# Second sequence's attention: softmax sums from pair sums of exponentials added on VectorE

## The chip, the cores and the metric

The kernel runs on all 8 cores of one Trainium2 chip. Each core works on its own two sequences of 2048 tokens out of 16, with no exchange between cores. The metric is the device time in microseconds of the slowest core for one execution.

## What is computed

One transformer layer on `x` of shape (16, 2048, 1024) in float32, cut to what matters here:

```python
def _L0_attn_ref(x, w_qkv, b_qkv, a_q, b_q, a_v, b_v, w_proj, b_proj):
    ...
    q = q + jnp.einsum('bhnr,rd->bhnd', jnp.einsum('bhnd,dr->bhnr', q, a_q), b_q) * LORA_SCALE
    v = v + jnp.einsum('bhnr,rd->bhnd', jnp.einsum('bhnd,dr->bhnr', v, a_v), b_v) * LORA_SCALE
    attn = jax.nn.softmax(jnp.einsum('bhnd,bhmd->bhnm', q, k) * ATTN_SCALE, axis=-1)
    out = jnp.einsum('bhnm,bhmd->bhnd', attn, v)
    out = out.transpose(0, 2, 1, 3).reshape(Bb, Nn, Cc)
    return out @ w_proj + b_proj
...
x = x + _L0_attn_ref(_layernorm(x, axis=-1), ...)
x = x + _L0_ffn_ref(_layernorm(x, axis=-1), ...)
```

There are 16 heads of 64. The feed-forward part quantizes activations per row and weights to three levels, and is a gated network of width 4096. The softmax denominator of a query is the sum of the exponentials over all 2048 keys.

## The kernel before

Every engine has its own written-out program, and semaphores order them: `mark(instruction, name, key)` counts a signal up, and `e.wait_ge(*at(name, key))` waits for it. Each core does its two sequences (`s` = 0, 1) one after the other. An instruction queue is strictly in order, so what stands behind a waiting instruction waits too.

Attention of a sequence has 32 windows (`w`) of 16 steps (`kt`), 512 steps (`n`) in all. A window is one pair of heads (`j = w // 4`) and 512 queries (`qw = w % 4`); a step is 128 keys. For a step:

- TensorE (`scores`) makes the scores of both heads of the pair, two matmuls of 64 rows, in one of two pairs of PSUM banks.
- ScalarE takes the exponential of both at once (128 x 1024) into a bf16 tile `exps`.
- TensorE (`pv`) multiplies the exponentials with the values, two matmuls of 64 columns into bank 4 or 5, and then with a block of ones (`oneb`), two more into bank 6. Bank 6 so holds the denominators at the end of the window, the signal `den`.

TensorE's program goes by pairs of steps: `scores(n)`, two matmuls of the projection that makes q and k of the next head pair (`qk_part`, into bank 7; windows 0 to 27 have it), `scores(n + 1)`, `pv(n - 2)`, `pv(n - 1)`. Eight matmuls of `qk_part` make a tile, so one is complete every 8 steps; VectorE evicts it with the bias (`qk_evict`, line 668, signal `qke`), and `qk_part` of the next tile waits for that. In windows 29 (from step 8) to 31 there is instead one unit of eight matmuls of the output projection in each pair of steps (`proj`, line 1234; 20 units, `x` = 0 to 19), also into bank 7. VectorE evicts each unit onto the residual rows `xr` (`pj_evict`, line 917, signal `pres`), and the next unit waits for it. GpSimd adds the bias to later rows of `xr` (`bias_add`, line 519) and issues the stores.

At the start of a window VectorE finishes the one before: `norm_den` transposes bank 6 into `dsb` (line 723, signal `dcp`, for which the first ones matmul of the new window waits), `norm_rec` takes the reciprocal (line 729), `norm_spread` transposes it back (line 736), and `norm_out` multiplies bank 4 or 5 with it into `o_fm` (line 743, signal `onm`).

In windows 30 and 31 VectorE also does the second layer norm and quantization of the first rows (`ln2_dve`), in four groups of 8 steps: at step 3 of a group statistics (line 932), at step 5 the normalization (line 937), the row's maximum (line 939) and four small operations, at step 7 two passes of 1024 elements (lines 951 and 955). ScalarE takes a logarithm and an exponential for it at step 4.

In the first sequence VectorE does other work besides (folding and ternary weights), and nothing of the change touches it.

Of the kernel before, what the change touches and what calls it, by code (L numbers as in the profile page):

```python
# [7 lines left out]
BF16 = mybir.dt.bfloat16  # L8
# [70 lines left out]
def build_once(cfg, known):  # L79
# [3 lines left out]
    NST = NWIN * KT  # L83
# [25 lines left out]
    def sb(name, shape, dtype, offset):  # L109
        size = int(np.prod(shape[1:])) * mybir.dt.size(dtype)  # L110
        assert SB_BASE + offset + size <= SB_TOP, (name, offset + size)
        return nc.alloc_sbuf_tensor_at(name, list(shape), dtype, offset=SB_BASE + offset)
# [25 lines left out]

    exps = sb("exps", [128, 4, 2, 512], BF16, HK)
    silu = sb("silu", [128, 2, 512], F32, HK)  # L140
    hqt = sb("hqt", [128, 2, 512], F32, HK + 4096)
# [48 lines left out]
    def cl(i, n=1):  # L190
# [8 lines left out]
        setup lodp fmm fold stat rstd xn tr xcp vmm vev qkm qke  # L199
        sc ex den dcp rec spr onm wred wsum wmean wtn  # L200
        pj bpa pres st2 rs2 xn2 qc xq xi xtr xt gsc
# [21 lines left out]
    def units(w):  # L223

        return [i for i, n in enumerate(SUM_AT + TERN_AT) if n // KT == w]

    def x2_tile(s, ti):
# [301 lines left out]
    def act(e):  # L529
        e.wait_ge(*at("setup", "eps"))  # L530
        for s in range(BL):
            if s == 0:
                ln1_act(e, s)
            for n in range(NST):
                w, kt = divmod(n, KT)
                e.wait_ge(*at("sc", s, n))
                mark(e.activation(exps[:, n % 4, :, :], PS[:, 2 * (n % 2):2 * (n % 2) + 2, :], AF.Exp,  # L537
                                  scale=ASCALE), "ex", s, n)
                if w in (NWIN - 2, NWIN - 1):

                    ln2_act(e, s, 0, (w - NWIN + 2) * KT + kt, 8, 4)
                if n - 1 in XT0_AT:
                    xt_copy(e, s, 0, XT0_AT.index(n - 1), 4)
# [96 lines left out]
    def dve(e):  # L640
# [14 lines left out]
        for s in range(BL):  # L655
# [61 lines left out]
            def norm_den(w):  # L717

                if w >= 0:
                    e.wait_ge(*at("den", s, w))  # L720
                    if w >= 1:
                        e.wait_ge(*at("spr", s, w - 1))
                    mark(e.transpose(dsb[:, 0, :], PS[:, 6, :]), "dcp", s, w)  # L723
# [44 lines left out]
            def wmean():  # L768
# [7 lines left out]
                mark(e.reciprocal(cl(c_wr, 3), cl(c_wm, 3)), "wmean", "r")  # L776

            for w in range(NWIN):
                j, qw = divmod(w, 4)
                for kt in range(KT):  # L780
                    n = w * KT + kt
                    if kt == 0:
                        if qw > 0 and j + 1 < NP:
# [14 lines left out]
                        if pj_of(n + 2):  # L798
                            pj_evict(s, e, *pj_of(n + 2), 7)
                    if kt == 8 and j + 1 < NP:  # L800
                        qk_evict(j + 1, 2 * qw, 7)
                        if s == 0 and w in FOLD:
                            fold_round(w, 1)
# [5 lines left out]
                    if s == 0 and (n - 5 if kt == 8 else n) in TERN_AT and kt != 3:  # L809
                        wtern(TERN_AT.index(n - 5 if kt == 8 else n), True)  # L810
                    if kt not in (1, 3) and pj_of(n - 1):
                        pj_evict(s, e, *pj_of(n - 1), 7)
# [186 lines left out]
    def pe(e):  # L999
# [8 lines left out]
        for s in range(BL):  # L1008
# [74 lines left out]
            def pv(n):  # L1083
# [5 lines left out]
                for a in range(2):  # L1089
                    e.matmul(PS[64 * a:64 * a + 64, 4 + w % 2, :], v_tm[:, kt, j * 128 + a * 64:j * 128 + a * 64 + 64],  # L1090
                             exps[:, n % 4, a, :], start=kt == 0, stop=kt == KT - 1)
                if kt == 0 and w >= 1:
# [4 lines left out]
                if kt == KT - 1:  # L1097
                    mark(m, "den", s, w)

            def scores(n):  # L1100
# [16 lines left out]
            for n in range(0, NST, 2):  # L1117
# [34 lines left out]
                if n >= 2:  # L1152
                    pv(n - 2)
                    pv(n - 1)
            pv(NST - 2)
            pv(NST - 1)
            for g in range(NG):
                for n in range(32):
# [210 lines left out]
```

## Time and profile before

| what | us |
|---|---|
| median of 3 runs | 2867.38 (2866.81 to 2867.51) |
| the profiled execution, its own time | 2869.12 |
| the span of its slowest core, core 7 | 2867.6 |
| spans of the eight cores | 2859.3 to 2867.6 |
| attention of the second sequence in the span | 1547.5 to 2131.3 |

The span is from a core's first to its last instruction. Engines in the rows: PE is TensorE's matmuls, DVE is VectorE, ACT is ScalarE, POOL is GpSimd. Times of instructions are from the span's start. The granted TensorE clock of the eight cores is 0.994 to 0.997 of full speed on the mean over the span.

### The profile page before, as it was taken

To read this page: it belongs to the slowest core of one execution; us is meant where nothing else is said; L and a number is where in the kernel's file an instruction comes from. 1 tells how busy PE (TensorE), PEld (TensorE's weight loads), DVE (VectorE), ACT (ScalarE), POOL (GpSimd) and SP (SyncE) were. 2 spreads that over 40 slices of the span, in tenths; PEclk is the share of its full clock that TensorE was granted. 3 is DMA by queue.
4 is the path that set the end of the run, shared out by engine and by line. 5 is a ranking of instruction groups with operands and counts; after the bars stand their busy time and mean duration, and the time that the engine had idled before them with its cause. 6 is when DMAs were issued, how large, how long until landed. Compare 5 with 4: busy or idle time off the path is not lost.

```text
span 2867.6 us, 46337 instructions; the slowest of 8 cores (2859.3 to 2867.6 us)
## 1 busy us (share of the span) xinstructions
PE 2770.1 (97%) x15957; PEld 1143.8 (40%) x15957; DVE 1487.4 (52%) x2431; ACT 1547.3 (54%) x1793; POOL 170.5 (6%) x178
## 2 busy tenths in 40 slices
PE   5999999998999999999999999999999999999998
PEld 2333333333444444444443333333334444444443
DVE  5577766764877637255553222222276572753541
ACT  2388888895544414133323888888853251431330
POOL 0000011113111000000000000000130100000000
PEclk9999999999999999999999999999999999999999
DMA  7487776547563333342550000000262333232233
GB/s 185 131 273 250 246 217 184 180 144 199 176 221 121 118 110 106 116 103 82 182 171 8 8 8 8 9 8 1 67 191 96 113 107 127 89 109 97 97 94 112
DMA packets 97662, 348.85 MB, mean 122 GB/s; under 512 B 10144, under 2 KB 14240, under 8 KB 82848
## 3 DMA queue, kind: packets, MB, share of 16 engines
q1 hardware_dynamic: 74944, 282.44, 31.2%
q0 software_dynamic: 22496, 63.45, 8.1%
q8 instruction: 140, 2.29, 0.3%
q14 instruction: 82, 0.67, 0.1%
HBM read 308.10 MB, written 50.33 MB: 125 GB/s over the span
## 4 chain that ended last, share of the span: by engine, by line
PE 86%; DVE 5%; DMA 4%; issue 3%; ACT 2%; POOL 0%; DVEq 0%; SPq 0%; POOLq 0%; ACTq 0%
PE ps_all L1173 28%; PE ps_all L1296 15%; PE ps_all L1112 10%; PE ps_all L1026 9%; PE ps_all L1090 8%; PE ps_all L1095 7%; PE ps_all L1019 3%; PE ps_all L1270 2%; PE ps_all L1234 2%; DMA s_x<-xr 1%; DMA wv<-w_v 1%; DMA xr<-x 1%; ACT exps L537 1%; DVE wst L764 1%; DVE wtmp L766 1%
## 5 line engine op out<-in xcount | busy, mean ns | idle before, releaser
L537 ACT ACTIVATE exps<-ps_all 128x1024 bf16<-128x1024 f32 x1024 | 1004.4, 1023 | 265.6 <-PE ps_all L1112 260.1
L1173 PE MATMUL ps_all<-gus,xi_fm 128*128 128x512 fp8e4 x4096 | 918.1, 379 | 5.9 <-DVE hbuf L832 5.9
L556 ACT ACTIVATE silu<-ps_all,col 128x512 f32<-128x512 f32 x256 | 176.5, 689 | 759.4 <-PE ps_all L1173 759.1
L1173 PEld LDWEIGHTS ps_all<-gus,xi_fm 128*128 128x128 bf16 x4096 | 391.4, 98 | 446.4 <-issue 10.2
L1296 PE MATMUL ps_all<-ds,hi_fm 128*128 128x512 fp8e4 x2048 | 452.1, 380 | 3.2 <-DVE hi_fm L987 3.2
L1112 PE MATMUL ps_all<-qk 64*128 64x512 bf16 x2048 | 400.0, 387 | 8.8 <-ACT exps L537 5.3
L1090 PE MATMUL ps_all<-exps,v_tm 128*64 128x512 bf16 x2048 | 404.4, 392 | 0.0
L1095 PE MATMUL ps_all<-exps,oneb 128*64 128x512 bf16 x2048 | 392.1, 379 | 0.0
L1026 PE MATMUL ps_all<-xn_fm,wqk 128*128 128x512 bf16 x1024 | 295.5, 384 | 6.0 <-DVE qk L668 6.0
L1296 PEld LDWEIGHTS ps_all<-ds,hi_fm 128*128 128x128 bf16 x2048 | 198.3, 98 | 234.6 <-issue 6.7
L668 DVE TENSOR_SCALAR qk<-ps_all,bqkc 128x512 bf16<-128x512 f32 x128 | 95.8, 749 | 351.6 <-PE ps_all L1026 351.3
L1112 PEld LDWEIGHTS ps_all<-qk 64*128 64x128 bf16 x2048 | 99.0, 93 | 424.7 <-issue 422.9
L636 ACT ACTIVATE hqt<-hbuf,col 128x512 f32<-128x512 bf16 x256 | 203.3, 806 | 68.4 <-DVE hq L975 68.4
L832 DVE SCALAR_TENSOR_TENSOR hbuf<-ps_all,col,silu 128x512 bf16<-128x512 f32 x256 | 191.5, 748 | 87.8 <-ACT silu L556 86.2
L987 DVE COPY hi_fm<-ps_all 128x512 bf16<-128x512 bf16 x256 | 107.7, 421 | 209.2 <-PE ps_all L1270 209.0
L1090 PEld LDWEIGHTS ps_all<-exps,v_tm 128*64 128x64 bf16 x2048 | 114.2, 108 | 169.1 <-issue 116.9
L837 DVE TENSOR_REDUCE col<-hbuf 128x1 f32<-128x512 bf16 x256 | 174.3, 681 | 8.3 <-DVE hbuf L832 0.9
L995 DVE SCALAR_TENSOR_TENSOR xd<-ps_all,col,xd 128x512 f32<-128x512 f32 x64 | 43.6, 743 | 248.8 <-PE ps_all L1296 248.8
L1095 PEld LDWEIGHTS ps_all<-exps,oneb 128*64 128x64 bf16 x2048 | 115.8, 110 | 52.6 <-issue 0.2
L1234 PE MATMUL ps_all<-wp,o_fm 128*128 128x512 bf16 x512 | 119.4, 383 | 14.7 <-DVE xr L917 11.6
L1019 PE MATMUL ps_all<-wv,xn_fm 128*128 128x512 bf16 x512 | 117.1, 387 | 16.4 <-DMA wv<-w_v 16.4
L723 DVE STREAM_TRANSPOSE dsb<-ps_all 128x512 f32<-128x512 f32 x64 | 45.9, 717 | 143.7 <-PE ps_all L1095 143.6
(98 smaller groups left out, 1680.5 us busy)
## 6 DMA issues: line engine op xcount, KB each, us to landing
wst<-w_ffn SPq DMA_DIRECT2D x83, 1024.0 KB, 7.6
gus<-s_g SPq DMA_DIRECT2D x64, 512.0 KB, 3.9
gus<-s_u SPq DMA_DIRECT2D x64, 512.0 KB, 4.9
ds<-s_d SPq DMA_DIRECT2D x128, 256.0 KB, 3.0
xs<-x SPq DMA_DIRECT2D x32, 512.0 KB, 5.6
xr<-x SPq DMA_DIRECT2D x32, 512.0 KB, 5.2
s_x<-xr POOLq DMA_DIRECT2D x32, 512.0 KB, 5.3
rl<-s_x SPq DMA_DIRECT2D x32, 512.0 KB, 4.7
```

The lines of the kernel that those rows point to most:

```text
L537: mark(e.activation(exps[:, n % 4, :, :], PS[:, 2 * (n % 2):2 * (n % 2) + 2, :], AF.Exp, scale=ASCALE), "ex", s, n)
L556: mark(e.activation(silu[:, n % 2, :], PS[:, 2 * (n % 2), :], AF.Silu, scale=cl(c_gs + (g % 2) * GT + k)), "si", s, g, n)
L636: mark(e.activation(hqt[:, b % 2, :], hbuf[:, g % 2, k, fw * 512:(fw + 1) * 512], AF.Identity, scale=cl(c_hs + (g % 2) * GT + k), bias=cl( ...
L832: mark(e.scalar_tensor_tensor(hk, PS[:, 2 * (n % 2) + 1, :], cl(c_us + (g % 2) * GT + k), silu[:, n % 2, :], ALU.mult, ALU.mult), "h", s, ...
L1019: m = e.matmul(PS[:, v_bank(s, i) + h, :], xn1_fm[:, cc, i * 128:(i + 1) * 128], wv[:, cc, h * 512:(h + 1) * 512], start=cc == 0, stop=cc ...
L1026: m = e.matmul(PS[:, bank, :], wqk[:, j % 2, t, cc * 128:(cc + 1) * 128], xn1_fm[:, cc, w * 512:(w + 1) * 512], start=cc == 0, stop=cc == ...
L1090: e.matmul(PS[64 * a:64 * a + 64, 4 + w % 2, :], v_tm[:, kt, j * 128 + a * 64:j * 128 + a * 64 + 64], exps[:, n % 4, a, :], start=kt == 0, ...
L1095: m = e.matmul(PS[64 * a:64 * a + 64, 6, :], oneb[:, 0:64], exps[:, n % 4, a, :], start=kt == 0, stop=kt == KT - 1)
L1112: m = e.matmul(PS[:, 2 * (n % 2) + a, :], qk[hs_, j % 2, 1, kt * 128:(kt + 1) * 128], qk[hs_, j % 2, 0, qw * 512:(qw + 1) * 512], start=Tr ...
L1173: m = e.matmul(PS[:, 2 * (n % 2) + u, :], xi_fm[:, g % 2, cc, k * 128:(k + 1) * 128], gus[:, fw % 2, u, cc * 512:(cc + 1) * 512], start=cc ...
L1234: m = e.matmul(PS[:, bank, :], o_fm[:, cc, ti * 128:(ti + 1) * 128], wp[:, cc, h * 512:(h + 1) * 512], start=cc == 0, stop=cc == CC - 1)
L1296: m = e.matmul(PS[:, 4 * hh + k, :], src[:, fi, k * 128:(k + 1) * 128], ds[:, c % 4, x, :], start=fi == 0, stop=fi == 31)
```

## The change

For the second sequence alone (`s > 0`):

- The exponentials go to six tiles of their own (`exps1`, step `n` to tile `n % 6`) instead of four.
- After each odd step VectorE adds the two exponential tiles of a pair of steps, bf16 in and out, 128 x 1024 (`pair_add`, signal `add`), into one of two tiles `pairs`.
- The ones matmuls leave `pv`. The new function `ones(m)` multiplies the pair sum `m` with `oneb`, two matmuls for two steps, behind the `pv` of the pair of steps that follows.
- VectorE's order changes. The eviction of q and k moves from steps 8 and 0 to steps 7 and 15, ahead of that step's addition. A projection's eviction stands ahead of its step's addition. `norm_den` and `norm_rec` move from step 0 to step 3, behind the addition; `norm_spread` and `norm_out` to step 5, behind the addition.
- ScalarE waits for `add` before it reuses a tile.

```diff
+    exps1 = sb("exps1", [128, 6, 2, 512], BF16, Cb + 16384)
+    pairs = sb("pairs", [128, 2, 2, 512], BF16, Cb + 28672)
...
+                if s > 0 and n >= 6 and n % 2 == 0:
+                    e.wait_ge(*at("add", s, (n - 6) // 2))
...
-                    e.wait_ge(*at("den", s, w))
+                    e.wait_ge(*(at("den", s, w) if s == 0 else at("onp", s, w * KT // 2 + KT // 2 - 1)))
...
+            def pair_add(m):
+
+                e.wait_ge(*at("ex", s, 2 * m + 1))
+                if m >= 2:
+                    e.wait_ge(*at("onp", s, m - 2))
+                mark(e.tensor_tensor(pairs[:, m % 2, :, :], ex_tile(s, 2 * m), ex_tile(s, 2 * m + 1), ALU.add),
+                     "add", s, m)
...
-                    if kt == 0:
+                    if s > 0 and kt % 8 == 7 and j + 1 < NP:
+                        qk_evict(j + 1, 2 * qw + kt // 8, 7)
+                    if s > 0 and kt % 2 == 1:
+                        if pj_of(n - 1):
+                            pj_evict(s, e, *pj_of(n - 1), 7)
+                        pair_add(n // 2)
+                    if s > 0 and kt == 3:
+                        norm_den(w - 1)
+                        norm_rec(w - 1)
+                    elif s > 0 and kt == 5:
+                        norm_spread(w - 1)
+                        norm_out(w - 1)
+                    elif s == 0 and kt == 0:
...
+                if s > 0:
+                    return
...
+            def ones(m):
+
+                w, x = divmod(m, KT // 2)
+                if x == 0 and w >= 1:
+                    e.wait_ge(*at("dcp", s, w - 1))
+                e.wait_ge(*at("add", s, m))
+                for a in range(2):
+                    i = e.matmul(PS[64 * a:64 * a + 64, 6, :], oneb[:, 0:64],
+                                 pairs[:, m % 2, a, :], start=x == 0, stop=x == KT // 2 - 1)
+                mark(i, "onp", s, m)
...
+                if s > 0 and n >= 4:
+                    ones(n // 2 - 2)
             pv(NST - 2)
             pv(NST - 1)
+            if s > 0:
+                ones(NST // 2 - 2)
+                ones(NST // 2 - 1)
```

First place: TensorE, one pair of steps in windows 0 to 27 of the second sequence, the pair in which the first ones matmul of a window stands. `exps_61` is the new tile `exps1` in these rows. Before:

```order
L1112 MATMUL ps_all<-qk 128x512 [waits ex]
L1112 MATMUL ps_all<-qk 128x512
L1026 MATMUL ps_all<-xn_fm,wqk 128x512 x2
L1112 MATMUL ps_all<-qk 128x512 [waits ex]
L1112 MATMUL ps_all<-qk 128x512
L1090 MATMUL ps_all<-exps,v_tm 64x512 [waits ex,onm]
L1090 MATMUL ps_all<-exps,v_tm 64x512
L1095 MATMUL ps_all<-exps,oneb 64x512 [waits dcp]
L1095 MATMUL ps_all<-exps,oneb 64x512
L1090 MATMUL ps_all<-exps,v_tm 64x512 [waits ex]
L1090 MATMUL ps_all<-exps,v_tm 64x512
```

Now, at steps 4 and 5 of a window:

```order
L1153 MATMUL ps_all<-qk 128x512 [waits ex]
L1153 MATMUL ps_all<-qk 128x512
L1054 MATMUL ps_all<-xn_fm,wqk 128x512 x2
L1153 MATMUL ps_all<-qk 128x512 [waits ex]
L1153 MATMUL ps_all<-qk 128x512
L1118 MATMUL ps_all<-exps_61,v_tm 64x512 [waits ex]
L1118 MATMUL ps_all<-exps_61,v_tm 64x512
L1118 MATMUL ps_all<-exps_61,v_tm 64x512 [waits ex]
L1118 MATMUL ps_all<-exps_61,v_tm 64x512
L1137 MATMUL ps_all<-pairs,oneb 64x512 [waits dcp,add]
L1137 MATMUL ps_all<-pairs,oneb 64x512
```

The wait for `dcp` moved from the pair of steps 2 and 3 to that of steps 4 and 5, and one of two ones products is gone.

Second place: VectorE, one whole window of the same windows. Before:

```order
L723 STREAM_TRANSPOSE dsb<-ps_all 128x512 [waits den,spr]
L729 RECIPROCAL dsb<-dsb 128x16 [waits dcp]
L736 STREAM_TRANSPOSE dsb<-dsb 128x512 [waits rec,onm]
L743 TENSOR_TENSOR o_fm<-ps_all,dsb 128x512 [waits spr]
L668 TENSOR_SCALAR qk<-ps_all,bqkc 128x512 [waits qkm] x2
```

Now, from the first addition behind the eviction at step 15 of the window before:

```order
L791 TENSOR_TENSOR pairs<-exps_61 128x1024 [waits ex,onp] x3
L731 STREAM_TRANSPOSE dsb<-ps_all 128x512 [waits onp,spr]
L737 RECIPROCAL dsb<-dsb 128x16 [waits dcp]
L791 TENSOR_TENSOR pairs<-exps_61 128x1024 [waits ex,onp]
L744 STREAM_TRANSPOSE dsb<-dsb 128x512 [waits rec,onm]
L751 TENSOR_TENSOR o_fm<-ps_all,dsb 128x512 [waits spr]
L676 TENSOR_SCALAR qk<-ps_all,bqkc 128x512 [waits qkm]
L791 TENSOR_TENSOR pairs<-exps_61 128x1024 [waits ex,onp] x4
L676 TENSOR_SCALAR qk<-ps_all,bqkc 128x512 [waits qkm]
```

The eviction at step 7 now stands behind an addition that waits for ScalarE's exponential of step 5, and behind the transpose and the product of the norm; before it had VectorE to itself.

Third place: VectorE in window 30, from the projection's eviction at step 3 to the one at step 7. Before (the norm of the window's start stands further up):

```order
L932 BN_STATS col<-rl_83 128x6 [waits rl_in0]
L932 BN_STATS col<-rl_83 128x6
L934 BN_AGGR col<-col 128x2 [waits st2]
L917 TENSOR_TENSOR xr<-ps_all,xr 128x512 [waits pj,bpa]
L937 TENSOR_SCALAR rl_83<-rl_83,col 128x1024 [waits rs2]
L939 TENSOR_REDUCE col<-rl_83 128x1 [waits xn2]
```

Now:

```order
L791 TENSOR_TENSOR pairs<-exps_61 128x1024 [waits ex,onp]
L731 STREAM_TRANSPOSE dsb<-ps_all 128x512 [waits onp,spr]
L737 RECIPROCAL dsb<-dsb 128x16 [waits dcp]
L960 BN_STATS col<-rl_85 128x6 [waits rl_in0]
L960 BN_STATS col<-rl_85 128x6
L962 BN_AGGR col<-col 128x2 [waits st2]
L945 TENSOR_TENSOR xr<-ps_all,xr 128x512 [waits pj,bpa]
L791 TENSOR_TENSOR pairs<-exps_61 128x1024 [waits ex,onp]
L744 STREAM_TRANSPOSE dsb<-dsb 128x512 [waits rec,onm]
L751 TENSOR_TENSOR o_fm<-ps_all,dsb 128x512 [waits spr]
L965 TENSOR_SCALAR rl_85<-rl_85,col 128x1024 [waits rs2]
L967 TENSOR_REDUCE col<-rl_85 128x1 [waits xn2]
```

The additions and the two halves of the norm now share the gaps between projection evictions with the layer norm.

## Rows read from the trace of the kernel before

**Rows 1.** Stretches: us; busy us (instructions) per engine, granted clock, DMA share, GB/s.

```profile
1700.00:1800.00 100.00, 100.00 (x648) 31.09 (x648) 23.25 (x36) 89.83 (x94) 0.53 (x1) 1.00 0.03 6
...
2060.00:2130.00 70.00, 66.06 (x399) 25.16 (x399) 45.95 (x70) 42.21 (x49) 25.69 (x17) 1.00 0.70 196
```

**Rows 2.** Timeline, TensorE's matmuls: start, us, line, operation, count, idle and releaser.

```profile
1822.21 0.39 PE L1112 MATMUL ps_all<-qk 64*128 64x512 bf16 x2
1822.54 0.60 PE L1026 MATMUL ps_all<-xn_fm,wqk 128*128 128x512 bf16 x2
1823.07 0.39 PE L1112 MATMUL ps_all<-qk 64*128 64x512 bf16 x2
1823.39 0.41 PE L1090 MATMUL ps_all<-exps,v_tm 128*64 128x512 bf16 x2
1823.63 0.38 PE L1095 MATMUL ps_all<-exps,oneb 128*64 128x512 bf16 x2
1823.85 0.38 PE L1090 MATMUL ps_all<-exps,v_tm 128*64 128x512 bf16 x2
1824.06 0.38 PE L1095 MATMUL ps_all<-exps,oneb 128*64 128x512 bf16 x2
1824.38 0.39 PE L1112 MATMUL ps_all<-qk 64*128 64x512 bf16 x2
...
1826.23 0.38 PE L1095 MATMUL ps_all<-exps,oneb 128*64 128x512 bf16 x2
```

**Rows 3.** Timeline, ScalarE, windows with and without q and k projection.

```profile
1822.70 1.94 ACT L537 ACTIVATE exps<-ps_all 128x1024 bf16<-128x1024 f32 x2 [0.23 <-PE ps_all L1112]
...
2032.87 24.34 ACT L537 ACTIVATE exps<-ps_all 128x1024 bf16<-128x1024 f32 x25 [0.23 <-PE ps_all L1112]
```

**Rows 4.** Timeline, VectorE, an eviction and a window's norm.

```profile
1823.25 0.75 DVE L668 TENSOR_SCALAR qk<-ps_all,bqkc 128x512 bf16<-128x512 f32 x1 [7.92 <-PE ps_all L1026]
1826.80 0.72 DVE L723 STREAM_TRANSPOSE dsb<-ps_all 128x512 f32<-128x512 f32 x1 [2.79 <-PE ps_all L1095]
1827.62 0.26 DVE L729 RECIPROCAL dsb<-dsb 128x16 f32<-128x16 f32 x1
1828.05 0.71 DVE L736 STREAM_TRANSPOSE dsb<-dsb 128x512 f32<-128x512 f32 x1 [0.17 <-DVE dsb L729]
1828.86 0.69 DVE L743 TENSOR_TENSOR o_fm<-ps_all,dsb 128x512 bf16<-128x512 f32 x1
```

**Rows 5.** Timeline, VectorE in windows 30 and 31, layer norm and projection evictions.

```profile
2076.52 1.28 DVE L932 BATCH_NORM_STATS2 col<-rl 128x6 f32<-128x512 f32 x2
...
2079.47 1.34 DVE L937 TENSOR_SCALAR rl<-rl,col 128x1024 f32<-128x1024 f32 x1
2080.91 1.22 DVE L939 TENSOR_REDUCE col<-rl 128x1 f32<-128x1024 f32 x1
...
2084.26 3.44 DVE L955 TENSOR_SCALAR xis<-rl 128x1024 bf16<-128x1024 f32 x1
2087.62 0.68 DVE L917 TENSOR_TENSOR xr<-ps_all,xr 128x512 f32<-128x512 f32 x1
```

**Rows 6.** All instructions of line 955: duration ns min/median/max.

```profile
L955 DVE TENSOR_SCALAR xis<-rl x32: 693/694/5730, 673.5 to 2534.3; 128x1024 bf16<-128x1024 f32 x32
```

**Rows 7.** Timeline, TensorE in windows 30 and 31, around one projection unit.

```profile
2086.84 0.39 PE L1112 MATMUL ps_all<-qk 64*128 64x512 bf16 x2
2088.44 1.89 PE L1234 MATMUL ps_all<-wp,o_fm 128*128 128x512 bf16 x8 [1.21 <-DVE xr L917]
2090.26 0.39 PE L1112 MATMUL ps_all<-qk 64*128 64x512 bf16 x2
```

**Rows 8.** Timeline, GpSimd in window 30.

```profile
2084.78 2.36 POOL L519 TENSOR_TENSOR xr<-xr,bpb 128x1024 f32<-128x1024 f32 x1
```

**Rows 9.** Timeline, the last exponential and the first feed-forward matmul.

```profile
2129.55 1.02 ACT L537 ACTIVATE exps<-ps_all 128x1024 bf16<-128x1024 f32 x1 [0.60 <-PE ps_all L1112]
...
2131.27 0.39 PE L1173 MATMUL ps_all<-gus,xi_fm 128*128 128x512 fp8e4 x1
```

More of the change, by code:

```diff
@@ L199, in build_once @@
         setup lodp fmm fold stat rstd xn tr xcp vmm vev qkm qke
-        sc ex den dcp rec spr onm wred wsum wmean wtn
+        sc ex add onp den dcp rec spr onm wred wsum wmean wtn
         pj bpa pres st2 rs2 xn2 qc xq xi xtr xt gsc
@@ L225, in units, with ex_tile @@
         return [i for i, n in enumerate(SUM_AT + TERN_AT) if n // KT == w]
+    def ex_tile(s, n):
+        return exps[:, n % 4] if s == 0 else exps1[:, n % 6]
     def x2_tile(s, ti):
@@ L536, in act @@
                 e.wait_ge(*at("sc", s, n))
-                mark(e.activation(exps[:, n % 4, :, :], PS[:, 2 * (n % 2):2 * (n % 2) + 2, :], AF.Exp,
+                if s > 0 and n >= 6 and n % 2 == 0:
+                    e.wait_ge(*at("add", s, (n - 6) // 2))
+                mark(e.activation(ex_tile(s, n), PS[:, 2 * (n % 2):2 * (n % 2) + 2, :], AF.Exp,
                                   scale=ASCALE), "ex", s, n)
@@ L799, in dve @@
                             pj_evict(s, e, *pj_of(n + 2), 7)
-                    if kt == 8 and j + 1 < NP:
+                    if s == 0 and kt == 8 and j + 1 < NP:
                         qk_evict(j + 1, 2 * qw, 7)
@@ L810, in dve @@
                         wtern(TERN_AT.index(n - 5 if kt == 8 else n), True)
-                    if kt not in (1, 3) and pj_of(n - 1):
+                    if s == 0 and kt not in (1, 3) and pj_of(n - 1):
                         pj_evict(s, e, *pj_of(n - 1), 7)
@@ L1090, in pv @@
                     e.matmul(PS[64 * a:64 * a + 64, 4 + w % 2, :], v_tm[:, kt, j * 128 + a * 64:j * 128 + a * 64 + 64],
-                             exps[:, n % 4, a, :], start=kt == 0, stop=kt == KT - 1)
+                             ex_tile(s, n)[:, a, :], start=kt == 0, stop=kt == KT - 1)
+                if s > 0:
+                    return
                 if kt == 0 and w >= 1:
```

## The prediction

> **What bounds the kernel now.** I read the table of stretches first, to see which engine is full where. In the attention of the second sequence TensorE is busy 100 of 100 us, ScalarE 89.8 and VectorE 23.3, at full granted clock; in windows 30 and 31 TensorE is busy 66.06 of 70 us, VectorE 45.95 [rows 1]. So windows 0 to 27 are bound by TensorE's instruction stream, and what counts there is what a pair of steps costs it. Then the timeline of TensorE: a pair begins at 1822.21 and the next at 1824.38, 2.17 us. The scores start at 0 and 0.86, the q and k projection at 0.33, the four products behind at 1.18, 1.42, 1.64 and 1.85 [rows 2]. The durations of 0.38 overlap; the cost is the distance of starts, about 0.215 us for a product of two matmuls. Then ScalarE: in this stretch it starts 0.49 us behind the scores, takes 1.94 us for two exponentials and waits 0.23. From window 28 on, with no projection, 25 run without a gap in 24.34 us: 24 distances of 0.97, so 1.94 a pair [rows 3]. So ScalarE is only 0.2 us a pair from being the bound.
>
> **The ones matmuls.** 512 products of two matmuls become 256. A pair saves one distance, 0.215 us, and becomes 2.17 - 0.215 = 1.95 us. ScalarE's 1.94 fits just under it; its own floor is lower still, since the second exponential of a pair ends 1.94 after the first begins and each alone takes 1.02: a start distance of 0.92, so 1.84 a pair [rows 3, 9]. A window of eight pairs saves 1.72 us if nothing waits; 28 windows 48 us.
>
> **The addition.** No row shows a bf16 addition with both inputs in SBUF. Its nearest rows have the same 128 x 1024 elements: 0.69 us for line 955, SBUF to SBUF with bf16 out [rows 6], and 1.22 us for the reduction of line 939 [rows 5]. I take 0.69, since all three tiles are bf16 and dense, and keep 1.22 for a rival; nothing suggests less than 0.6. The Trainium skill, page "VectorE: DVE Perf Modes", section on the perf-mode tier table, has `tensor_tensor` on bf16 in SBUF at two elements a cycle, 1224 ns for 2048, from which 1024 would be an estimated 0.69. Eight additions are 5.5 us of a window of 17, where VectorE has idle time enough: their sum costs nothing. What they cost is by whom they stand.
>
> **One window by hand.** Let 0 be the start of the scores of step 4. Latencies: VectorE to TensorE 0.14 (line 917 ends at 2088.30, the projection starts at 2088.44 [rows 5, 7]); TensorE to VectorE 0.19 (1826.61 to 1826.80 [rows 2, 4]); an independent VectorE instruction starts 0.08 before its predecessor's end (2087.62 against 2087.70 [rows 5]), a dependent one 0.10 after it (1827.52 to 1827.62 [rows 4]). ScalarE to VectorE I take as 0.10.
> - The exponential of step 3 ends at 0.49 + 1.94 - 1.95 = 0.48. Addition 0.58 to 1.27, behind it the transpose 1.19 to 1.91. The first ones product of the window wants to start at 1.64 and waits for it until 2.05: **stall 0.41**. Before, the transpose ended at 1827.52 [rows 4], 0.97 into a pair in which the ones product waiting for it is due at 1.42.
> - Steps 6 and 7 so begin at 1.95 + 0.41 = 2.36. The addition of step 5 needs the first of the two `pairs` tiles back: the ones product ends at 2.43, so 2.62 to 3.31. Then the transpose back 3.23 to 3.94, the product 4.04 to 4.73, and only then the eviction of q and k, 4.65 to 5.40 (0.75, 0.71, 0.69 and 0.75 [rows 4]). TensorE may go on at 5.54 and wants to at 2.36 + 1.95 + 0.33 = 4.64: **stall 0.90**. The scores of step 9 stand behind it, so ScalarE idles too and nothing is caught up.
> - At step 15 there is no norm: the addition of step 13 ends at 1.27 of its pair, the eviction at about 1.95, and TensorE wants it at 2.28: no stall.
>
> A window so costs 17.33 - 1.72 + 1.31 = 16.92 us. Windows 1 to 27 gain 27 x 0.41 = 11.1 us, window 0, which has no norm, 1.6. In window 28 and half of 29 TensorE has slack, and I count 0.5 for the shorter way from one exponential to the next scores. If the eviction were not behind the norm, the 0.90 would be worth 24 us more.
>
> **Windows 29.5 to 31.** A pair here has eight projection matmuls: 2.17 - 0.86 + 2.15 = 3.46 us, where 2.15 is 0.33 and the 1.82 from 2088.44 to 2090.26 [rows 2, 7]. 20 pairs save 20 x 0.215 = 4.3. The eviction starts some 2.05 after its unit, ends 0.69 later and frees bank 7 at 2.9, against 3.24 wanted: it may be 0.35 late. The addition starts about 1.4 behind an eviction, as it waits for the exponential of step n + 1. Before the next eviction is due 1.8 us are left, and 1.2 of it after the addition. Into that gap go:
> - step 3: the denominators' transpose and reciprocal (about 1.1) and statistics and their end (1.5) [rows 4, 5]: 1.3 late, stall 0.9. ScalarE's exponential of step 5 waits for these statistics too, so the next addition is about 1 us late;
> - step 5: transpose and product (1.4), then line 937 (0.8 unheld), line 939 (1.22) and the small ones (0.8): with that 1 us late the eviction is 3.8 late, stall 3.4;
> - step 7: two passes, of which line 955 took 3.44 instead of 0.69 while GpSimd ran its bias addition [rows 5, 6, 8]: stall 2.1.
>
> The second group of a window has no norm: 4.0 of stall in window 30, 0 in window 31, where the end comes first. Both windows: 6.4 + 4.0 + 6.0, with 0.5 in window 29 some 17 us. Before, it was 70 - 66.06 = 3.9 [rows 1]. Sum: -4.3 + 17 - 3.9 = +8.8.
>
> **The end.** The last exponential ends at 2130.57, and the feed-forward part starts 0.7 later [rows 9]. Now an addition of 0.69, a latency and a ones product stand between: +0.5 if VectorE is free, +1.6 if it is behind. I take 1. Six tiles make ScalarE's new wait harmless: the addition it needs was due four exponentials earlier. First sequence, feed-forward part and all DMAs stay as they are.
>
> **Sum.** -1.6 - 11.1 - 0.5 + 8.8 + 1.0 = -3.4 us on the profiled 2869.12, so 2865.7; from the median, 1.7 lower, 2864. A measurement of this kernel tells about 0.2%, 5.7 us, from no change.
>
> **Rivals.**
> - *The stalls are smaller* (addition starts earlier, or VectorE's chain is tighter). For it: a chain of six instructions in which 0.1 each is half the stall. Against it: each duration is from a row. With half of both stalls, 27 x 0.65 = 18 us more: 2846. With none the full 48 and 4: about 2815.
> - *The addition goes at 1.22.* First stall 0.94, second 1.4, and the eviction at step 15 misses by 0.35: 2.7 against 1.72 saved, so +1.0 a window, 27 us; with some 12 more in the last windows and 1.6 + 11.1 not gained, 2915. It decides from about 0.9 us on.
> - *Additions and GpSimd's bias additions exclude each other.* Line 955 shows such a hold, by 2.75 us [rows 5, 6, 8]. Eight bias additions of 2.36 us fall into the last windows, each right behind an eviction, just where an addition ends. An eviction has 1.2 + 0.35 = 1.55 to spare behind an addition in a plain pair and nothing in the pairs with the layer norm: a hold of 2.36 costs 0.8 in the first and all of it in the second. With four to eight met, +3 to +13, so 2867 to 2877, slower from six on. The Trainium skill, page "SBUF — State Buffer", section "Who interferes with whom", has a VectorE instruction with two SBUF inputs contending with a GpSimd instruction that reads SBUF. By that rule each addition that starts within a bias addition waits for its end. No row shows it for an addition, line 955 being a one-input pass.
> - *ScalarE takes over as the bound.* Its 24 distances of 0.97 a step leave 0.01 a pair. If they don't shrink to 0.92, any slip costs; with 0.05 a pair on 224 pairs +11: 2875.
>
> **How the numbers follow.** The balance as summed, -10 to +4: 0.45, of which over half (0.26) lies within 5.7 of the median before. Smaller stalls 0.20 (with the full saving 0.05 of it). Addition at 1.22: 0.07. Exclusion: 0.20. ScalarE: 0.08. Faster: 0.20 and 0.18 of the first: 0.38. No change: 0.26 of the first, 0.10 of the exclusion and 0.02 of ScalarE: 0.38. Slower: 0.24. The range, 2846 to 2883, reaches from the half stalls to the exclusion and ScalarE with a window's slip of 0.3 us more; outside it stay the full saving and the addition at 1.22. The forecast's own range is 2857 to 2868.
>
> **What would show it.** Right, if VectorE's additions take 0.69, a window 16.9 instead of 17.33, and TensorE waits once a window about 0.4 at a ones product and about 0.9 at the q and k projection, on VectorE each time, and stands still for some 17 us in windows 30 and 31. The pair outside the stalls should be 1.95. It is wrong if ScalarE runs without gaps in windows 1 to 27, if additions last longer than 0.7 there, or if the waits at the projection evictions in the last windows stay near 4 us.

## The result, and the profile after

| | before | after |
|---|---|---|
| median, us | 2867.38 (2864.81 to 2869.3) | 2893.15 |
| the same without disturbed executions | 2867.38 | 2884.21 |
| ratio after to before | | 1.0067, 95% interval 1.0046 to 1.0087 |
| attention of the second sequence, median of eight cores | 581.6 | 598.0 |
| of it window 0 | 16.88 | 15.25 |
| windows 1 to 27, each | 17.33 | 17.14 |
| windows 28, 29, 30 | 15.5, 21.6, 29.0 | 17.5, 23.0, 40.1 |
| window 31 and the end | 30.6 | 40.0 |
| from the end of that attention to the end of the span | 735.9 | 736.9 |

The change made the kernel slower, by 0.67%; I had forecast a gain of 3.4 us and a range that ends at 2883. A window's time is the distance from its first scores matmul to that of the next; the columns are medians of eight cores, so their parts don't add up exactly. In two of the five executions after the change, and in some of most kernels, the cores of one die ran at a lower clock, so ratios and all medians below are of the others, and the stretches of the run e4 are those of the undisturbed cores 0 to 3. The profiled execution is the one of 2893.15; its slowest core also took some 7 us more than the median core behind attention.

The stretches of the kernel after, its slowest core 5 (busy us and instructions of each engine, granted clock, DMA share, GB/s):

```profile
1700.00:1800.00 100.00, 92.47 (x562) 26.37 (x562) 53.11 (x83) 90.83 (x94) 0.53 (x1) 1.00 0.03 7
2060.00:2130.00 70.00, 51.92 (x264) 17.29 (x262) 53.48 (x69) 31.55 (x36) 21.89 (x14) 0.93 0.52 166
```

Against [rows 1] (core 7 of the kernel before, so the second stretch is not at quite the same place in the work): in windows 0 to 27 TensorE now has gaps, and VectorE went from 23.25 to 53.11 us. In the late windows TensorE fell from 66.06 to 51.92 busy us of 70, and its clock is no longer full.

One window by hand, as [rows 2, 4] showed it before. VectorE of core 5 (start, duration, line, operation, count, idle before and its releaser):

```profile
1826.16 0.69 DVE L791 TENSOR_TENSOR pairs<-exps 128x1024 bf16<-128x1024 bf16 x1 [1.37 <-ACT exps L545]
1826.77 0.71 DVE L731 STREAM_TRANSPOSE dsb<-ps_all 128x512 f32<-128x512 f32 x1
1827.93 0.26 DVE L737 RECIPROCAL dsb<-dsb 128x16 f32<-128x16 f32 x1 [0.46 <-DVE dsb L731]
1828.24 0.69 DVE L791 TENSOR_TENSOR pairs<-exps 128x1024 bf16<-128x1024 bf16 x1
1828.85 0.70 DVE L744 STREAM_TRANSPOSE dsb<-dsb 128x512 f32<-128x512 f32 x1
1829.66 0.69 DVE L751 TENSOR_TENSOR o_fm<-ps_all,dsb 128x512 bf16<-128x512 f32 x1
1830.27 0.74 DVE L676 TENSOR_SCALAR qk<-ps_all,bqkc 128x512 bf16<-128x512 f32 x1
```

TensorE of the same core and window:

```profile
1823.50 0.39 PE L1153 MATMUL ps_all<-qk 64*128 64x512 bf16 x2
...
1825.13 0.38 PE L1137 MATMUL ps_all<-pairs,oneb 128*64 128x512 bf16 x2
1825.45 0.39 PE L1153 MATMUL ps_all<-qk 64*128 64x512 bf16 x2
...
1827.73 0.41 PE L1137 MATMUL ps_all<-pairs,oneb 128*64 128x512 bf16 x2 [0.47 <-DVE dsb L731]
...
1831.15 0.59 PE L1054 MATMUL ps_all<-xn_fm,wqk 128*128 128x512 bf16 x2 [0.75 <-DVE qk L676]
```

The plain pair is 1825.45 - 1823.50 = 1.95 us, as forecast, and the addition takes 0.69. The ones product stands 1.63 behind the start of its pair in the plain pair, and comes 2.28 behind it in the pair with the transpose: a stall of 0.65. The q and k projection wants to start at 1830.34, 0.32 behind its scores at 1830.02, and starts at 1831.15: 0.81. TensorE's waits of core 5 between 1700 and 1900 (us in total, times, longest), some twelve windows:

```profile
PE ps_all L1054 <- DVE qk L676: 9.0, 12, 0.7
PE ps_all L1137 <- DVE dsb L731: 5.9, 12, 0.6
```

The late windows, on core 7. First GpSimd, which issues a store of rows (line 531) and right behind it adds the bias to others (line 525):

```profile
2055.76 0.75 POOL L531 DMA_DIRECT2D s_x<-xr  x1 [23.99 <-DVE xr L945]
2056.53 2.36 POOL L525 TENSOR_TENSOR xr<-xr,bpb 128x1024 f32<-128x1024 f32 x1
...
2071.25 0.72 POOL L531 DMA_DIRECT2D s_x<-xr  x1 [4.60 <-DVE xr L945]
2072.00 2.36 POOL L525 TENSOR_TENSOR xr<-xr,bpb 128x1024 f32<-128x1024 f32 x1
```

VectorE of core 7 beside it:

```profile
2056.28 3.17 DVE L791 TENSOR_TENSOR pairs<-exps 128x1024 bf16<-128x1024 bf16 x1 [1.12 <-ACT exps L545]
2059.37 0.68 DVE L945 TENSOR_TENSOR xr<-ps_all,xr 128x512 f32<-128x512 f32 x1
...
2071.46 3.45 DVE L791 TENSOR_TENSOR pairs<-exps 128x1024 bf16<-128x1024 bf16 x1 [0.75 <-ACT exps L545]
2074.84 0.70 DVE L731 STREAM_TRANSPOSE dsb<-ps_all 128x512 f32<-128x512 f32 x1
2075.64 0.26 DVE L737 RECIPROCAL dsb<-dsb 128x16 f32<-128x16 f32 x1
2075.81 1.22 DVE L960 BATCH_NORM_STATS2 col<-rl 128x6 f32<-128x512 f32 x2
2077.14 0.21 DVE L962 BATCH_NORM_AGGREGATE col<-col 128x2 f32<-128x12 f32 x1
2077.31 0.69 DVE L945 TENSOR_TENSOR xr<-ps_all,xr 128x512 f32<-128x512 f32 x1
```

An addition that takes 0.69 elsewhere takes 3.17 and 3.45 here and ends 0.56 and 0.55 us behind the bias addition beside it. That is the hold of [rows 5, 8], now on an addition with an eviction or the norm queued behind it. A core has six or seven of these between windows 28 and 31, which take 12.4 to 15.0 us more than unheld ones would. Passes of the layer norm are held too, as in the kernel before; here one of line 983 on core 7, beside a bias addition of 2086.06 to 2088.41:

```profile
2085.99 2.98 DVE L983 TENSOR_SCALAR xis<-rl 128x1024 bf16<-128x1024 f32 x1
```

On seven cores three passes of line 983 are held, 6.8 us in all; on core 4 it is two of them and one of line 979, 7.3 us. In the kernel before the layer norm's passes were held for 4.8 to 8.9 us. TensorE of core 7 behind the addition of 2071.46, and its waits from 2025 to 2145:

```profile
2075.79 0.41 PE L1137 MATMUL ps_all<-pairs,oneb 128*64 128x512 bf16 x2 [1.83 <-DVE dsb L731]
2076.13 0.39 PE L1153 MATMUL ps_all<-qk 64*128 64x512 bf16 x2
2078.15 3.57 PE L1280 MATMUL ps_all<-wp,o_fm 128*128 128x512 bf16 x8 [1.63 <-DVE xr L945]
```

```profile
PE ps_all L1280 <- DVE xr L945: 15.7, 9, 3.5
...
PE ps_all L1137 <- DVE dsb L731: 4.1, 3, 1.8
```

Before, the first of these waits was 3.9 us in three times on this core, and the second was not there. The eight projection matmuls take 3.57 instead of 1.89 [rows 7]. Two stretches of core 7 say why (PEclk is the last column but two):

```profile
2030.00:2077.00 47.00, 37.13 (x220) 12.54 (x220) 29.42 (x34) 30.09 (x31) 11.06 (x7) 1.00 0.31 91
2077.30:2084.00 6.70, 5.85 (x18) 1.60 (x18) 5.16 (x12) 3.35 (x5) 0.00 (x0) 0.50 0.39 130
```

After the waits of 1.83 and 1.63 the granted clock stands at 0.50, the lower of its two levels, 1.2 GHz. On every core it does so in the late windows for 13.7 to 20.5 us of some 120, where before it stood at 1.00 throughout.

### The profile page after: what moved, and what is told of

Read it like the earlier page. It is cut to its first block, busy times and chain, and to the rows that moved or that the text cites. A ratio compares the mean times of both kernels' runs of the same rounds, so it can differ in the third digit from the quotient of the medians.

```text
span 2891.6 us, 46588 instructions; the slowest of 8 cores (2875.1 to 2891.6 us)
## 1 busy us (share of the span) xinstructions
PE 2734.1 (95%) x15445; PEld 1117.1 (39%) x15445; DVE 1662.3 (57%) x2687; ACT 1546.4 (53%) x1793; POOL 169.9 (6%) x178
## 4 chain that ended last, share of the span: by engine, by line
PE 70%; ACT 11%; DVE 7%; issue 7%; DMA 4%; POOL 0%; DVEq 0%; ACTq 0%; POOLq 0%; SPq 0%
PE ps_all L1219 28%; PE ps_all L1342 15%; ACT exps L545 11%; PE ps_all L1153 5%; PE ps_all L1054 5%; PE ps_all L1118 4%; PE ps_all L1047 3%; PE ps_all L1125 3%; PE ps_all L1316 2%; PE ps_all L1280 2%; DMA s_x<-xr 1%; DMA wv<-w_v 1%; DMA xr<-x 1%; DVE qk L676 1%; DVE dsb L731 1%
## 5 line engine op out<-in xcount | busy, mean ns | idle before, releaser
L1118 PE MATMUL ps_all<-exps,v_tm 128*64 128x512 bf16 x2048 | 364.5, 394 | 0.3 <-ACT exps L545 0.3
L791 DVE TENSOR_TENSOR pairs<-exps 128x1024 bf16<-128x1024 bf16 x256 | 190.2, 743 | 248.2 <-ACT exps L545 236.1
L1125 PE MATMUL ps_all<-exps,oneb 128*64 128x512 bf16 x1024 | 197.3, 382 | 0.0
L1118 PEld LDWEIGHTS ps_all<-exps,v_tm 128*64 128x64 bf16 x2048 | 93.7, 108 | 145.3 <-issue 119.3
L1047 PE MATMUL ps_all<-wv,xn_fm 128*128 128x512 bf16 x512 | 115.1, 382 | 17.0 <-DMA wv<-w_v 17.0
L1054 PEld LDWEIGHTS ps_all<-xn_fm,wqk 128*128 128x128 bf16 x1024 | 66.5, 97 | 145.3 <-issue 123.6
```

The lines of the kernel that those rows point to most:

```text
L791: mark(e.tensor_tensor(pairs[:, m % 2, :, :], ex_tile(s, 2 * m), ex_tile(s, 2 * m + 1), ALU.add), "add", s, m)
L1047: m = e.matmul(PS[:, v_bank(s, i) + h, :], xn1_fm[:, cc, i * 128:(i + 1) * 128], wv[:, cc, h * 512:(h + 1) * 512], start=cc == 0, stop=cc ...
L1054: m = e.matmul(PS[:, bank, :], wqk[:, j % 2, t, cc * 128:(cc + 1) * 128], xn1_fm[:, cc, w * 512:(w + 1) * 512], start=cc == 0, stop=cc == ...
L1125: m = e.matmul(PS[64 * a:64 * a + 64, 6, :], oneb[:, 0:64], exps[:, n % 4, a, :], start=kt == 0, stop=kt == KT - 1)
```

## The experiments

Windows and stretches are medians of eight cores as above, "late" being window 28 to the first feed-forward matmul: 96.7 us before the change and 120.2 after. The runs e1 to e4 were on one chip, where the kernel before had a median of 2869.55 us, and e5 to e7 on another, where it had 2867.57. Ratios are to the kernel before on the same chip.

| kernel | median | ratio, 95% interval | window of 1 to 27 | late | attention |
|---|---|---|---|---|---|
| before | | | 17.33 | 96.7 | 581.6 |
| after | 2884.21 | 1.0067 [1.0046, 1.0087] | 17.14 | 120.2 | 598.0 |
| e1_den_first | 2877.98 | 1.0029 [1.0001, 1.0058] | 16.98 | 115.5 | 589.3 |
| e2_out_late | 2867.40 | 0.9986 [0.9965, 1.0006] | 16.34 | 120.2 | 576.6 |
| e3_pairs_to_w27 | 2868.37 | 0.9992 [0.9960, 1.0024] | 17.14 | 98.6 | 576.6 |
| e4_no_bias | 2873.99 | 1.0008 [0.9983, 1.0034] | 17.14 | 108.7 | 586.7 |
| e5_combined | 2824.12 | 0.9851 [0.9837, 0.9865] | 15.65 | 98.0 | 535.8 |
| e6_both_orders | 2839.69 | 0.9903 [0.9887, 0.9919] | 15.65 | 115.1 | 552.9 |
| e7_short_late_adds | 2867.29 | 0.9998 [0.9988, 1.0007] | 17.14 | 101.0 | 578.9 |

**e1, the denominators' transpose ahead of the addition.**

```diff
+                    if s > 0 and kt == 3:
+                        norm_den(w - 1)
                     if s > 0 and kt % 2 == 1:
...
                     if s > 0 and kt == 3:
-                        norm_den(w - 1)
                         norm_rec(w - 1)
```

> The changed kernel with one move: in the second sequence at step 3 VectorE transposes the denominators of the window before ahead of that step's addition and not behind it. The theory of VectorE's order: in the changed kernel TensorE waits about 0.65 us a window at the first ones product for this transpose. Ahead of the addition it can start when the last ones product of the window before ends, some 0.2 us into the pair of steps 4 and 5, and is done by 1.1, so that wait goes: a window of 17.14 us becomes about 16.5, and 27 windows gain 16 to 18 us; windows 28 to 31 gain at most 2. The rival, that ScalarE bounds the windows (its exponentials run without a gap from step 9 to step 5 of the next window): it fills the gap, the wait at the eviction of q and k grows, and a window stays above 17.0.

A window fell by 0.16 us only. TensorE's waits on core 5 between 1700 and 1900 have one line left of the two:

```profile
PE ps_all L1055 <- DVE qk L676: 15.4, 12, 1.3
```

And VectorE and TensorE at that place:

```profile
1823.30 0.69 DVE L791 TENSOR_TENSOR pairs<-exps 128x1024 bf16<-128x1024 bf16 x1 [0.95 <-ACT exps L545]
1823.91 0.70 DVE L744 STREAM_TRANSPOSE dsb<-dsb 128x512 f32<-128x512 f32 x1
1824.72 0.69 DVE L751 TENSOR_TENSOR o_fm<-ps_all,dsb 128x512 bf16<-128x512 f32 x1
1825.33 0.74 DVE L676 TENSOR_SCALAR qk<-ps_all,bqkc 128x512 bf16<-128x512 f32 x1
```

```profile
1826.22 0.59 PE L1055 MATMUL ps_all<-xn_fm,wqk 128*128 128x512 bf16 x2 [1.28 <-DVE qk L676]
```

The wait at the ones product is gone and that at the projection grew from 0.75 to 1.28. From the scores of step 4 to the end of the eviction it is 1826.07 - 1820.65 = 5.42 us here and was 1831.01 - 1825.45 = 5.56 in the kernel after: 0.14 less, about what the window gained. The chain of addition, transpose, product and eviction is released by the exponential of step 5, which ends 2.48 behind the scores of step 4 in both kernels; the 0.14 is the reciprocal, which stood ahead of that addition. The scores of that step are issued ahead of the ones product that stalled, so its stall doesn't delay them. It only used up time in which TensorE would have waited for the eviction anyway. A full stall back, as expected, was wrong. The wait at the projection grew, which the rival also said, but not for its reason: in e5 ScalarE takes 1.96 a pair and lets a window take 15.65.

**e2, the norm's transpose back and product at step 9 instead of 5.**

```diff
-                    elif s > 0 and kt == 5:
+                    elif s > 0 and kt == (9 if w < 28 else 5):
```

> The changed kernel with one move: in windows 0 to 27 of the second sequence the transpose back and the product of the norm go from step 5 to step 9, so they stand behind the eviction of q and k at step 7 and not ahead of it. The theory of VectorE's order: the eviction then starts when its matmuls end, TensorE's wait of 0.75 to 0.81 us at the q and k projection of step 8 goes, and a window of 17.14 becomes 16.3 to 16.4: 20 to 22 us for 27 windows. New waits could come at step 15, where the eviction already costs 0.14. The rival, ScalarE as the bound: a window stays above 17.0.

Now the other line of the two is left, on core 5:

```profile
PE ps_all L1137 <- DVE dsb L731: 5.9, 12, 0.6
```

A window fell by 0.80, as the theory had it, and the late part stayed. The eviction behind the norm is worth 27 x 0.80 = 21.6 us; the prediction had said 24.

**e3, pair sums only to window 27.** From window 28 on each step again has its own ones matmuls, and VectorE the order of before.

```diff
+    PW = 28
...
-                if s > 0 and n >= 6 and n % 2 == 0:
+                if s > 0 and 6 <= n < PW * KT + 6 and n % 2 == 0:
...
-                    if s > 0 and kt % 2 == 1:
+                    if s > 0 and w < PW and kt % 2 == 1:
...
-                if s > 0 and n >= 4:
+                if s > 0 and 4 <= n <= PW * KT:
                     ones(n // 2 - 2)
```

> The changed kernel with the pair sums in windows 0 to 27 alone; windows 28 to 31 of the second sequence are as in the kernel before (a ones product for every step, the norm at the window's start, the evictions where they were; the exponentials stay in the six tiles). If the loss is all in the last windows and the way it grows there: windows 28 to 31 and the way to the feed-forward part cost what they cost before (15.5, 21.6, 29.0 and 30 to 33 us), with at most 1.5 more at the change from one scheme to the other; the lost clock in them is gone; and the whole is faster than before by the 1.6 us of window 0 and the 5.3 of windows 1 to 27: 2860 to 2863. If the slower feed-forward part (up to 7 us on two cores) has another cause than the lost clock of these windows, it stays and the whole is above 2865.

The late part is back at 98.6 us, 1.9 above the kernel before, 1.4 of it in window 28, where the two schemes meet. The stretch that had lost most (core 3):

```profile
2060.00:2130.00 70.00, 68.55 (x414) 27.29 (x413) 47.35 (x77) 41.51 (x48) 28.40 (x18) 1.00 0.74 208
```

The clock is at 1.00 again, and on no core did it fall in the late windows. So the loss in attention belongs to the late windows alone; nothing of it is handed on from windows 0 to 27. The whole missed its expectation of 2860 to 2863: attention gained 5.0 us, and the interval of the ratio takes that in, but doesn't tell it from no change. Two cores still took 740.9 and 741.6 us behind attention where the median is 736.4, so what slows some cores there is not the lost clock of the late windows. Its cause stays open.

**e4, GpSimd's bias additions of the second sequence on one column.** The bias is left out in the other columns.

```diff
-        mark(e.tensor_tensor(xr[:, ti % 4, :], xr[:, ti % 4, :], bpb[:], ALU.add), "bpa", s, ti)
+        f = slice(0, C if s == 0 else 1)
+        mark(e.tensor_tensor(xr[:, ti % 4, f], xr[:, ti % 4, f], bpb[:, f], ALU.add), "bpa", s, ti)
```

> The changed kernel; GpSimd's bias addition in the second sequence runs on one column of 1024, so the projection's bias is left out for the rest, and all waits and DMAs stay. If GpSimd's bias addition holds VectorE's additions (four of 3.2 to 3.5 us in windows 29 and 30 of core 7, and two of 1.4 to 1.6 in window 28): none is longer than 0.9, window 28 falls to 15.0 to 15.3 us, window 30 from 38.8 to some 33, and windows 29 to 31 together by 8 to 12 us; the kernel then takes 2870 to 2880. If the additions' mere load on VectorE between two evictions makes the loss: windows 29 to 31 fall by less than 4 us, most of it where line 983 was held. If the issue of a DMA holds an addition too, additions of 1.2 to 1.5 us are left right behind the evictions.

All additions of core 3 (duration ns min/median/max), and TensorE's largest group of waits from 2020 to 2145:

```profile
L792 DVE TENSOR_TENSOR pairs<-exps x256: 679/693/694, 1547.2 to 2130.1; 128x1024 bf16<-128x1024 bf16 x128
```

```profile
PE ps_all L1281 <- DVE xr L946: 10.7, 5, 3.3
```

No addition is held any more; the stores of GpSimd, which are still issued, hold none. The bias additions are the holders, and without them the late part is 120.2 - 108.7 = 11.5 us shorter. Not all of that is the price of held additions, since the passes of line 983 aren't held any more either. Windows 28 and 29, where additions alone were held, are 3.1 us shorter. Window 30, with three held additions and one held pass, is 7.7 shorter, and window 31, with two held passes and at most one addition, 1.6. So held additions cost between 3.1 and some 10 us, and no run tells it closer. The expectation held but for window 28, 15.7 instead of 15.0 to 15.3. Another 12.0 us over the kernel before remain, though in that kernel bias additions held the layer norm.

**e7, short additions from window 28 on, beside e4.** The sums of the last four windows then cover 32 of 512 columns a head, and the ones products read old values in the rest.

```diff
-                mark(e.tensor_tensor(pairs[:, m % 2, :, :], ex_tile(s, 2 * m), ex_tile(s, 2 * m + 1), ALU.add),
-                     "add", s, m)
+                f = slice(0, 512 if m < 28 * KT // 2 else 32)
+                mark(e.tensor_tensor(pairs[:, m % 2, :, f], ex_tile(s, 2 * m)[:, :, f],
+                                     ex_tile(s, 2 * m + 1)[:, :, f], ALU.add), "add", s, m)
```

> The changed kernel with GpSimd's bias additions of the second sequence narrowed to one column (as in the run without them before), and from window 28 on each VectorE addition narrowed from 512 to 32 columns a head, so that the sums of the last four windows are not the right ones; every wait and every instruction stays in its place. The run without bias additions left windows 30 and 31 at 32.4 and 38.4 us against 29.0 and 30.6 before the change. Theory (what is left there is VectorE's own load: 0.69 us an addition in the gaps that the layer norm needs, and the chain behind): with additions of about 0.15 us window 30 falls to about 29 and window 31 to about 31 to 32, no or less stretch at half the granted clock, some 10 us less than without the bias additions alone. Rival (what is left is the new order itself: evictions and additions that wait for the exponential of step n + 1 in VectorE's queue, whatever an addition takes): windows 30 and 31 stay above 31 and 36, and VectorE's idle time ahead of the additions grows.

All additions of core 2, and TensorE's waits of core 7 from 2020 to 2145:

```profile
L793 DVE TENSOR_TENSOR pairs<-exps x256: 179/692/694, 1541.6 to 2115.8; 128x1024 bf16<-128x1024 bf16 x112, 128x64 bf16<-128x64 bf16 x16
```

```profile
PE ps_all L1282 <- DVE xr L947: 8.0, 5, 2.9
```

The late part is 101.0, window 30 at 30.2 and window 31 at 34.4. So the additions' own 0.69 us, with the lost clock that they bring, were worth 108.7 - 101.0 = 7.7 us, nearer to the theory, which had 10, than to the rival. The rival may have a share too: 4.3 us over the kernel before remain with short additions, 3.8 of it in window 31 and the end. They are what the order, the 0.18 of a short addition and the clock leave together; only their sum is shown. On the four cores on which the clock stayed full window 30 is 29.4, window 31 is 33.7 and the late part 99.4. On two cores it was at half for 6.8 us, and the late part is 102.4; on the other two for 10.2 us, and it is 103.9. TensorE's gaps in it don't explain the difference: they are 13.3 to 13.4 us on these four and 13.3 to 14.6 on the others. So it is the clock's price: 3.0 and 4.5 us, 0.44 for each us at half.

**e6, both orders of e1 and e2, additions to the end.** Its edits are those two.

> The changed kernel with the two orders of e5 (transpose first, norm's product at step 9 in windows before 28), but with additions to the end. It holds the late windows apart from the others: windows 1 to 27 as in e5, about 15.8 us; the late windows cost what they cost in the kernel with the transpose first alone, some 15 to 20 us more than before the change. Theory: the gain of the orders and the late loss add up, so the whole is e5's time plus 17, about 2846. Rival (the late loss depends on how the windows ahead ran, as the tiles of the layer norm and GpSimd's bias additions are fed by DMAs that were issued earlier): the late loss differs by over 5 us from the 15 to 20, and the whole lies below 2840 or above 2852.

The window is 15.65 and the late part 115.1, 18.4 above the kernel before and within the 15 to 20; the difference to e5 is 17.1 us of attention and 15.6 of the medians. So the late loss adds to the windows' gain. The 2846 that I expected were too high by 6: a window took 15.65 and not 15.8, 4 us in 27, and the kernel before is 2 us faster on this chip. That the whole lies just below the rival's 2840 is therefore no sign for it. Five or six additions a core are held here too. With the transpose first, e1 and e6, the late part is 5 us shorter than without it, e2 and after.

**e5, the three edits of e1, e2 and e3 together.**

> All three edits at once: additions of pairs and their ones products only in windows 0 to 27 of the second sequence, the denominators' transpose ahead of the addition of step 3, and the norm's transpose back and product at step 9 instead of 5, so that the eviction of q and k at step 7 has only its own additions ahead of it. Theory (the two stalls of a window lie in series on VectorE, and each edit alone leaves one of them; the late loss comes only from additions in windows 28 to 31): a window of 1 to 27 falls from 17.14 to about 15.8 us (8 pairs of 1.95 and some 0.2), 27 x 1.53 = 41 us below the kernel before, window 0 1.6 below it, window 28 some 1.4 above it for the change of scheme, windows 29 to 31 as before, no stretch at half the granted clock: attention about 540 instead of 581.6, and the whole about 2829 against 2870, ratio 0.9857. Rival (ScalarE is the bound as soon as the stalls go, at its 1.94 a pair and with its own waits): windows of 16.2 or more, ScalarE without a gap, the whole at 2840 or above. Rival (another VectorE chain is next, behind steps 9 and 15): TensorE waits on VectorE at the product of the even windows' projection at step 15 or at the products that need the norm's banks, windows of 16.3, the whole 2843.

Core 5 (stretch, ScalarE, and all additions):

```profile
1700.00:1800.00 100.00, 99.84 (x618) 28.55 (x612) 57.41 (x91) 99.07 (x104) 1.06 (x2) 1.00 0.05 10
```

```profile
1814.40 20.61 ACT L547 ACTIVATE exps<-ps_all 128x1024 bf16<-128x1024 f32 x21
```

```profile
L793 DVE TENSOR_TENSOR pairs<-exps x224: 647/692/694, 1550.7 to 1986.6; 128x1024 bf16<-128x1024 bf16 x112
```

TensorE of this core waited in none of the windows between 1700 and 1900. A window is eight pairs of 1.95 and 0.05 more, the attention takes 45.8 us less than before the change, and the kernel 1.49%, the fastest of all. ScalarE now runs without a gap too, twenty-one exponentials in 20.61 us: 0.98 each, so 1.96 a pair. The rivals, both with windows above 16, fell. The two stalls together were 17.14 - 15.65 = 1.49 a window, where the two single edits gave 0.16 and 0.80: the 0.53 that they lack in sum is the part that either stall covered of the other.

## Why the prediction was wrong

The forecast for the second sequence's attention was -3.4 us; it came to 598.0 - 581.6 = +16.5. The 19.9 us between them, by the terms of the sum:

| term | forecast | measured | missed by |
|---|---|---|---|
| window 0 | -1.6 | -1.6 | 0 |
| windows 1 to 27 | -11.1 | 27 x (17.136 - 17.333) = -5.3 | 5.8 |
| window 28 to the end, order and load | -0.5 + 8.8 + 1.0 = +9.3 | 108.7 - 96.7 = +12.0 | 2.7 |
| what the bias additions hold | a rival's | 120.2 - 108.7 = +11.5 | 11.5 |

The last two rows are sound in their sum, 23.5 for 9.3, and not in their split. The forecast's +8.8 already had 2.1 us of stall for each held pass of line 955, and e4 takes these holds away too; the part of the 11.5 that is theirs belongs into the row above.

- **What bounds the kernel, the ones matmuls, the addition's time.** Right. A pair is 1.95 us, an addition 0.69. The rival at 1.22 fell.
- **ScalarE beside TensorE.** Right as far as the stalls last: in e5, without them, ScalarE follows at 1.95 to 1.96 a pair and never makes TensorE wait. The rival fell.
- **The window by hand.** The places and the chain were right: two stalls, on VectorE each time. The sizes were off, 0.65 and 0.81 for 0.41 and 0.90. Two latencies of the first were too short. The addition starts 0.71 into its pair (1826.16 - 1825.45) and not 0.58, as it follows the exponential by 0.18 and not 0.10 and that ends 0.05 later; and the ones product starts 0.25 behind the transpose's end (1827.73 - 1827.48) and not 0.14. These 0.24 a window are most of the 5.8 us of windows 1 to 27. I had taken the latency of a projection unit for that of a product that waits for another signal. The whole window is 17.14 for 16.92, since the pairs and the end of a window come to 15.65 and not 15.6 too.
- **"If the eviction were not behind the norm, the 0.90 would be worth 24 us more."** 21.6 in e2. What the prediction didn't see is that the stalls lie in series on one chain (e1).
- **Windows 29.5 to 31.** The balance of a 4.3 us saving against new stalls was short: +12.0 for +9.3 even without any hold. In e7 short additions take 7.7 of it away.
- **The end.** On core 7 the last exponential ends at 2139.72 and the feed-forward part starts at 2142.10: 2.4 behind it, where it was 0.70 [rows 9]. So the price is 1.7 and not the 1.0 that I took between 0.5 and 1.6. It is the same on every core, 2.38 to 2.47 behind the last exponential. And it is the case that the prediction named, VectorE behind with its layer norm:

```profile
2137.55 2.17 ACT L545 ACTIVATE exps<-ps_all 128x1024 bf16<-128x1024 f32 x2
```

```profile
2141.76 0.41 PE L1137 MATMUL ps_all<-pairs,oneb 128*64 128x512 bf16 x2 [1.27 <-DVE pairs L791]
2142.10 3.19 PE L1219 MATMUL ps_all<-gus,xi_fm 128*128 128x512 fp8e4 x14
```

- **The exclusion, a rival at 0.20.** This is the step that failed: it belonged into the sum, where the forecast put it at nothing. Its mechanism was as written, an addition held by a bias addition. I let it stand as a rival because line 955, the pass that showed the hold, has one input. Held additions cost 3.1 to some 10 us, within the rival's own price of 3 to 13. Its place was only in part as written: each bias addition was to stand behind an eviction, but two run in window 28, where there is no projection, and hold two additions there. So window 28 took 17.5 us, 2.0 more than before, where the sum had a gain, and 15.7 without the bias additions. The hold alone, 11.5 on 2864, would have left the time inside the range; it took the 5.8 us of windows 1 to 27 and the 2.7 of the late order and load besides. The Trainium skill, page "SBUF — State Buffer", section "Who interferes with whom", has just this pair of instructions contend; the trace agrees, by 3.17 to 3.51 us for 0.69 in four additions of each core, and e4 shows none without the bias additions.
- **The clock.** No term of the sum stood for it. After TensorE's new waits the granted clock fell to 0.50 for 13.7 to 20.5 us. Its price is inside the rows above. By e7's 0.44 us for each us at half, the changed kernel's 13.7 to 20.5 us cost an estimated 6 to 9 of the late loss of 23.5. No run took the lost clock away and left the waits.

## What to carry to other kernels

When work moves onto an engine whose mean load is low, look at its place in the queue before its time: here two steps in another order on VectorE (e6) turned a loss of 0.67% into a gain of 0.97%, with the same number of additions. Two stalls on one engine's chain don't add up; take both away before judging either. Work that is free in the bulk of a loop may be dear in its last rounds, where other work shares the engine (e7: 7.7 us), so give it an end of its own.

## What the runs showed of the hardware

- An addition with both inputs in SBUF can be held by a GpSimd addition even when it is shown to start first: at 2056.28 and 2071.46 against 2056.53 and 2072.00, and it ends 0.56 and 0.55 us behind the GpSimd instruction. In all 112 such cases of the changed kernel, e1, e2 and e6 GpSimd had issued a store just before its addition. Where it had none to issue and had been waiting, in window 28, none of 19 additions that are shown to start first is held. One of them, on core 7, takes its 0.69, and the two bias additions from there on take 5.59 us together, where two took 4.66 in the kernel before:

```profile
2026.11 0.69 DVE L791 TENSOR_TENSOR pairs<-exps 128x1024 bf16<-128x1024 bf16 x1 [1.26 <-ACT exps L545]
2026.18 5.59 POOL L525 TENSOR_TENSOR xr<-xr,bpb 128x1024 f32<-128x1024 f32 x2 [139.28 <-DMA xr<-x]
```

  So the hold can go the other way too, and the shown starts alone don't tell which of the two is held. Whether the store ahead of it decides was not tried.
- The eviction onto `xr`, with one input in PSUM and one in SBUF, is never held: 15 of 64 on core 7 overlap a bias addition, and all 64 take 693 ns at most.
- A GpSimd store alone holds no addition: in e4 the longest of 256 on core 3 is 694 ns with every store in its place.
- The granted clock of core 7 fell to 0.50 after waits of TensorE of 1.2 to 1.8 us that came close together, in a part with 26.2 us of waits; in the kernel before, with 6.3 us of waits in the same part, it didn't fall. In e7, with 13.3 to 14.6 us of gaps on a core, it fell on four cores and not on the other four.
